# VectorE's preparation of the next layer inside the expert blocks: moved directly behind the copy of each upper product, and cut into finer pieces

**Profiler page.** How to read it: one execution, slowest core, us unless ns; L and a number is a source line. 1 busy time by engine, 2 the same in 40 slices (tenths; PEclk the granted TensorE clock), 3 DMA queues, 4 the chain that set the end, 5 groups by cost and what they waited for, 6 DMA issues and landing times.

```text
span 1865.4 us, 33990 instructions
## 1 busy us (share of the span) xinstructions
PE 1802.0 (97%) x11168; PEld 1535.0 (82%) x11168; DVE 1526.7 (82%) x2591; ACT 1367.8 (73%) x2760; POOL 1226.7 (66%) x1572
## 2 busy tenths in 40 slices
PE   7999999999999999998889999999999999999997
PEld 5888888888888788876777888888888888888876
DVE  8999989999989999974467788887778888888775
ACT  6788878888777787863566777777777777777765
POOL 5676565658765676533456777778777777777731
PEclk9999999999999999999999999999999999999999
DMA  2222332222222122331211000000020000000000
GB/s 62 52 55 49 67 63 55 59 48 60 55 60 51 49 58 52 100 96 39 77 50 53 26 21 9 27 26 26 24 77 15 15 15 15 15 15 10 9 1 23
DMA packets 80876, 78.40 MB, mean 42 GB/s; under 512 B 31328, under 2 KB 55776, under 8 KB 80448
## 3 DMA queue, kind: packets, MB, share of 16 engines
q1 hardware_dynamic: 78208, 71.08, 15.0%
q0 software_dynamic: 2496, 5.15, 0.8%
HBM read 29.19 MB, written 14.50 MB: 23 GB/s over the span
## 4 chain that ended last, share of the span: by engine, by line
PE 82%; DVE 8%; ACT 5%; issue 3%; POOL 1%; another core or an unknown queue 0%; ACTq 0%; DMA 0%; DVEq 0%; POOLq 0%
PE ps_t L676 8%; PE ps_o L686 7%; PE ps_o L687 6%; PE ps_s L737 6%; PE ps_s L738 6%; PE ps_s L2095 5%; PE ps_s L2093 5%; PE ps_s L2094 5%; PE ps_t L2159 3%; PE ps_o L2174 3%; PE ps_o L2176 3%; PE ps_o L2175 3%; DVE a_negmax L2307 2%; PE ps_t L1521 2%; PE ps_s L2608 2%
## 5 line engine op out<-in xcount | busy, mean ns | idle before, releaser
L2307 DVE TENSOR_REDUCE a_negmax<-ps_s 128x1 f32<-128x1024 f32 x256 | 312.1, 1219 | 50.2 <-PE ps_s L2095 47.6
L800 ACT ACTIVATE a_pth<-ps_t 128x512 fp32r<-128x512 f32 x512 | 279.3, 600 | 96.8 <-PE ps_t L676 96.6
L2233 ACT ACTIVATE a_p<-ps_s,a_negmax 128x1024 f32<-128x1024 f32 x256 | 286.5, 1119 | 86.3 <-DVE a_negmax L2307 85.2
L904 DVE TENSOR_REDUCE a_negmax<-ps_s 128x1 f32<-128x1024 f32 x256 | 312.8, 1222 | 32.9 <-PE ps_s L738 22.9
L869 DVE TENSOR_TENSOR a_ptl<-ps_t,a_pth 128x512 fp32r<-128x512 f32 x512 | 327.4, 681 | 12.2 <-ACT a_pth L800 11.8
L980 POOL TENSOR_SCALAR a_p<-a_p,a_rsum 128x1024 f32<-128x1024 f32 x256 | 288.5, 1127 | 54.1 <-POOL a_rsum L976 54.1
L2407 POOL TENSOR_TENSOR a_p<-a_p 128x1024 f32<-128x1024 f32 x128 | 307.1, 2399 | 10.7
L832 ACT ACTIVATE a_p<-ps_s,a_negmax 128x1024 f32<-128x1024 f32 x256 | 288.8, 1128 | 3.3 <-DVE a_negmax L904 3.3
L976 POOL TENSOR_TENSOR a_rsum<-a_sum,minus_one 128x1 f32<-128x1 f32 x256 | 141.2, 552 | 210.5 <-ACT a_p L832 209.9
L676 PEld LDWEIGHTS ps_t<-ident_r,a_pr 128*128 128x128 f32 x2048 | 201.0, 140 | 36.7 <-issue 9.9
L686 PE MATMUL ps_o<-a_pth,a_v 128*128 128x512 f32 x512 | 219.8, 429 | 3.4 <-ACT a_o L810 1.6
(11 more groups left out here) (337 smaller groups left out, 4142.5 us busy)
## 6 DMA issues: line engine op xcount, KB each, us to landing
a_q<-a_kh SPq DMA_DIRECT2D x62, 128.0 KB
a_q<-a_kl SPq DMA_DIRECT2D x62, 128.0 KB
a_kh<-a_kh SPq DMA_DIRECT2D x62, 128.0 KB
a_kl<-a_kl SPq DMA_DIRECT2D x62, 128.0 KB
a_mw_kept<-a_mw SPq DMA_DIRECT2D x8, 384.0 KB, 2.6
a_mw<-a_mw_kept SPq DMA_DIRECT2D x8, 384.0 KB, 3.0
f_raw<-in_ffn_w SPq DMA_DIRECT2D x2, 1408.0 KB, 8.2
f_xs<-f_xs_rows SPq DMA_DIRECT2D x2, 1235.0 KB, 9.3
```

Source lines behind the costliest of these rows:

```text
L904: dve.tensor_reduce(a0_negmax[:, s % 4:s % 4 + 1], ps_s[:, s % 2, :, :], AX.XY, ALU.max, negate=True)\
L2307: dve.tensor_reduce(a1_negmax[:, n % 2, m:m + 1], ps_s[:, m, :, :], AX.XY, ALU.max, negate=True)\
```

**Starting point.**

| | us |
|---|---|
| median of 3 runs | 1869.02 |
| lowest and highest run | 1867.28, 1869.65 |
| the profiled execution's own time | 1867.22 |
| its span, first to last instruction | 1865.4 |

**Task.**

```python
x = x + _layernorm(_L0_attn_ref(_layernorm(x), ...))
x = x + _layernorm(_L0_ffn_ref(_layernorm(x), ...))     # shared expert + 8 experts, the best 2 per token
x = x + _layernorm(_L1_attn_ref(_layernorm(x), ...))    # differential attention, 8 heads
x = x + _layernorm(_L1_ffn_ref(_layernorm(x), ...))
```

```python
w = scores / (jnp.sum(scores, axis=-1, keepdims=True) + 1e-06)
h = jnp.maximum(jnp.einsum('td,edh->teh', flat, ew1) + eb1[None, :, :], 0.0)
eo = jnp.einsum('teh,eho->teo', h, ew2) + eb2[None, :, :]
routed = jnp.einsum('teo,te->to', eo, comb)
```

**Change tried.** On VectorE the pieces of the preparation no longer stand at the end of step n, behind the bias addition of block n-2, but directly behind the copy of block n, ahead of the round's low part and of the bias addition. The splits of what TensorE put into ps_m in step n (`a_am`, `a_neglam`, the turned chunk, the queries) now stand in step n+1. The statistics are cut into their parts, the applications on ScalarE into halves, and the tables have new step numbers. On GpSimd the factors have a table of their own (A1_FACTORS), and the two `a1_keys` stand behind the sends of blocks 39 and 41 (before: 33 and 41). On TensorE the first chunk's turn moves from step 35 to 38 and the first two query products from steps 37 and 38 to 40 and 41; the second turn (43) and the last two query products (44, 45) stay.

```diff
             for n in range(STEPS):
                 if n < BLOCKS:
                     block_pre(n)
+                a1_dve_prepare(dve, n)
                 r = f0_round_at(n + 2)
                 if r is not None:
                     round_lo(r)
...
-                a1_dve_prepare(dve, n)
...
-        A1_COMBINE = {NB + 4: (0, 0), NB + 5: (0, 1), NB + 11: (1, 0), NB + 12: (1, 1)}
-        A1_STATS = {NB + 6: (0, 0), NB + 8: (0, 1), NB + 13: (1, 0), NB + 16: (1, 1)}
-        A1_APPLY = {NB + 7: (0, 0), NB + 10: (0, 1), NB + 15: (1, 0), NB + 18: (1, 1)}
-        A1_TURNS = (NB + 12, NB + 20)
-        A1_QUERIES = {NB + 14: 0, NB + 15: 1, NB + 21: 2, NB + 22: 3}
+        A1_COMBINE = {NB + 4: (0, 0), NB + 5: (0, 1), NB + 8: (1, 0), NB + 9: (1, 1)}
+        A1_STATS = {NB + 6: ((0, 0, 0), (0, 0, 1)), NB + 7: ((0, 0, 2),), NB + 11: ((0, 1, 0), (0, 1, 1)),
+                    NB + 12: ((0, 1, 2), (1, 0, 0)), NB + 13: ((1, 0, 1), (1, 0, 2)),
+                    NB + 17: ((1, 1, 0), (1, 1, 1), (1, 1, 2))}
+        A1_FACTORS = {NB + 5: (0, 0), NB + 10: (0, 1), NB + 11: (1, 0), NB + 15: (1, 1)}
+        A1_APPLY = {NB + 8: ((0, 0, 0),), NB + 9: ((0, 0, 1),), NB + 13: ((0, 1, 0),), NB + 14: ((0, 1, 1),),
+                    NB + 15: ((1, 0, 0), (1, 0, 1)), NB + 19: ((1, 1, 0), (1, 1, 1))}
+        A1_SUMS = (NB + 10, NB + 16)
+        A1_TURNS = (NB + 15, NB + 20)
+        A1_QUERIES = {NB + 17: 0, NB + 18: 1, NB + 21: 2, NB + 22: 3}
+        A1_KEYS_AT = (NB + 16, NB + 18)
...
-            elif n in A1_QUERIES:
-                a1_dve_q(dve, 0, A1_QUERIES[n], ps_m[:, :])
+            elif n - 1 in A1_QUERIES:
+                a1_dve_q(dve, 0, A1_QUERIES[n - 1], ps_m[:, :])
...
-            if n + 2 in A1_STATS:
-                c, i = A1_STATS[n + 2]
+            if n in A1_FACTORS:
+                c, i = A1_FACTORS[n]
                 norm_factors(pool, NORM_F0 + 2 * c + i, x1_par(c, i))
```

More of the change, by code:

```diff
@@ L1908, in a1_act_prepare @@
                 a1_act_q(act, 0, A1_QUERIES[n], ps_m[:, :])
[L1909 to L1912, removed]
+            for c, i, part in A1_APPLY.get(n, ()):
+                x1_apply(act, c, i, part)
         def a1_dve_prepare(dve, n):
@@ L1924, in a1_dve_prepare @@
                     .then_inc(S["a1_lprod_ready"], 1)
-            elif n == A1_AM:
+            elif n - 1 == A1_AM:
                 a1_dve_am(dve, 0, ps_m)
-            elif n == A1_LAM:
+            elif n - 1 == A1_LAM:
                 dve.wait_ge(S["a1_lexped"], 1)
@@ L1930, in a1_dve_prepare @@
                 step(dve.tensor_scalar(a1_neglam[:, :], a1_neglam[:, :], -LAMBDA_INIT, None, ALU.add))
-            elif n in A1_TURNS:
-                c = A1_TURNS.index(n)
+            elif n - 1 in A1_TURNS:
+                c = A1_TURNS.index(n - 1)
                 turn_dve(dve, TURN_F0 + c, c, ps_m[:, :])
-            elif n in A1_QUERIES:
-                a1_dve_q(dve, 0, A1_QUERIES[n], ps_m[:, :])
+            elif n - 1 in A1_QUERIES:
+                a1_dve_q(dve, 0, A1_QUERIES[n - 1], ps_m[:, :])
             if n in A1_COMBINE:
@@ L1939, in a1_dve_prepare @@
                 x1_combine(dve, c, k, 1)
[L1940 to L1946, removed]
+            if n in A1_SUMS:
+                c = A1_SUMS.index(n)
+                x1_sum(dve, c, 0)
+                x1_sum(dve, c, 1)
+            for c, i, part in A1_STATS.get(n, ()):
+                x1_stats(dve, c, i, part)
         def a1_pool_prepare(pool, n):
-            if n + 2 in A1_STATS:
-                c, i = A1_STATS[n + 2]
+            if n in A1_FACTORS:
+                c, i = A1_FACTORS[n]
                 norm_factors(pool, NORM_F0 + 2 * c + i, x1_par(c, i))
-            for c in range(2):
-                if n == list(A1_APPLY)[2 * c + 1]:
-                    a1_keys(pool, c)
+            if n in A1_KEYS_AT:
+                a1_keys(pool, A1_KEYS_AT.index(n))
         def a1_keys(pool, c):
```

**Effect.** About level: a run takes 0.21% less time than it did.

| | before | after |
|---|---|---|
| median, us | 1868.95 (21 runs) | 1865.14 (21 runs) |
| lowest and highest run, us | 1865.60, 1872.31 | 1862.07, 1867.20 |
| the profiled execution's own time, us | 1867.22 | 1863.57 |
| its span, us | 1865.4 | 1861.8 |
| stage from step 31's upper product to the first score, us | 46.18 | 42.70 |

The ratio after to before is 0.9979, with a 95% interval of 0.9973 to 0.9985: the medians lie 3.8 us apart, and the interval says 2.8 to 5.0. The forecast was 1866.3 us, a gain of 2.7.

What follows compares the result with a forecast made beforehand. Waits of TensorE (PE), not any engine's total, bind the preparation stretch: 9.9 us before, 6.6 after by (a) to (g), a gain of 3.3, less 0.6 beside GpSimd, 2.7. Forecast 1866.3 us, range 1863.3 to 1869.0.

Steps and rivals of the forecast that it cites:

- (a): Block 31's lower product waits 1.25 us, since GpSimd's factors for chunk 0's first normalization delay ScalarE's application and relus.
- (b): PE's product of block 35 waits 0.5 us for the low part of the round on VectorE.
- (c): Block 36's lower product waits 1.4 us, since factors for chunk 0's second normalization follow a late VectorE bias addition.
- (d): PE's turn of chunk 0 waits 0.4 us for the other half of the second normalization's application.
- (e): Block 38's relus stand behind relus, the chunk's copy and four tiles on ScalarE: wait 0.85 us.
- (f): Second to fourth query products wait about 0.4 us each for splits, the second turn for four tiles: 1.5 in all.
- (g): The last block's relus still end late, a PE wait of 0.7 us as before.
- allowance beside GpSimd: Price of GpSimd's factors in (a) beside VectorE's last addition of chunk 1: 0.6 us, the middle of 0 to 1.1.
- The load of f_got: First two additions of expert outputs now precede a bias addition; waiting for their load costs at most 0.1 us.
- the 2.03 that was to show a price above the one taken: Sign: GpSimd's factors taking longer than 2.03 us would mean shared reading of SBUF is dearer than taken.
- factors in time: Rival: one-step distances from factors to application suffice, (c), (d), (e) go; gain 5.4 to 6, about 1863.3; chance 0.25.
- the factors' delay count twice: Slower rival: delay of GpSimd's factors counts in both (a) and (c), stopping ScalarE's relus; 1872.7 us, chance 0.04.

Runs made afterwards that it cites:

- the move alone: Kernel before with VectorE's pieces directly behind the copy and the ps_m splits one step later, old tables: median 1867.95 us beside 1868.25, ratio 1.0000.
- the pieces alone: Kernel before with statistics, sums and additions behind the copy, ps_m splits left in place, old tables: median 1866.09 us beside 1867.61, ratio 0.9994.

**Why the prediction held, and where it missed.**

Its mechanism was right for the change as a whole: the waits for copies go, and a part comes back as waits for factors. Its size was too small, 2.7 us where the stage gained 3.48 and the medians 3.8, and the terms say where. The stage's waits after are 42.70 - 36.3 = 6.40, with PE's own work as the prediction had it. By starts they fall to its steps so:

| step | forecast, us | measured, us | where on PE |
|---|---|---|---|
| (a) factors, first normalization | 1.25 | 1.23 | lower product at 946.00 |
| (b) low part of the round | 0.5 | 0.55 | upper product at 949.38 |
| (c) factors, second normalization | 1.4 | 0.94 | lower product at 957.61 |
| (d) turn of chunk 0 | 0.4 | 0.58 | 959.07 |
| (e) relus of block 38 | 0.85 | 0.53 | lower product at 963.02 |
| (f) second turn and query products | 1.5 | 1.75 | 967.29 to 978.25 |
| (g) last block's relus | 0.7 | 0.82 | 981.02 |
| sum | 6.6 | 6.40 | |
| allowance beside GpSimd | 0.6 | in (a) already | |

- **The term that was mis-sized is the allowance of 0.6** for GpSimd's factors beside VectorE's addition. Only the first of the four factor instructions was longer, 0.42 instead of 0.19, beside the addition at 940.95; from the factors' start to ScalarE's it took 2.26 instead of 2.03. These 0.23 are part of the 1.23 of (a), and a shorter way from bias addition to factors (0.54 and 0.99 instead of 0.56 and 1.12) made up for most of them. The middle between 0 and 1.1 was the wrong choice: the measured price lies near the lower end.
- **(c) and (e) were too dear**, by 0.46 and 0.32. For (c), VectorE reached the bias addition of block 33 at 951.97 and not at 952.4, of which 0.14 is the earlier start of the whole stage, and from there to the application it took 3.61, not 3.71; PE alone would have been there 0.1 later than forecast. The small ones, (d), (f) and (g), were too cheap by 0.55 together, so that the sum came out within 0.2; that closeness is luck, as errors of 0.3 to 0.5 cancelled.
- **The load of f_got**: VectorE waited 1.24 for it ahead of the addition at 933.26, where at most 0.1 was allowed. No wait of PE follows from it, so the forecast of the cost held, but not that of the wait.
- **What would show it**: waits for copies, forecast below 1 us, are none. ScalarE's two waits for GpSimd were to be about 2 us each and are 1.54 and 1.59; the lower products behind them wait 1.23 and 0.94, where 1.2 to 1.4 was said. The query products wait 0.46, 0.37 and 0.46, for about 0.4. The four additions take 1.13 to 1.15, for 1.1. The way from factors to application took 2.26, over the 2.03 that was to show a price above the one taken, and yet its 0.23 lie under the 0.6: that sign was set too low.
- **The rivals**: factors in time did not come, nor did the factors' delay count twice; the second chain began sooner than forecast. The gain of 3.8 by the medians still lies just outside the 1 to 3.7 to which the forecast gave 0.62, in the band of the rival (a gain over 3.7, 0.25), without that rival's cause; the interval of 2.8 to 5.0 holds both.
- **What the prediction had not taken apart**: it summed up the change as one. It named the 0.4 of each query product, but not that the delay of the splits, 1.5 us of stage at the new tables, takes back more than the 0.88 that the place gains there; and it counted the keys' 1.47 among the 9.9 us of waits before without saying that this part needs nothing of the move.

What stays open: the differences under some 2 us rest on the stage of one trace for each kernel. Whether the clock falls behind the long wait in every execution of the two kernels that showed it is not known: from 850 to 915 us, ahead of the preparation, the mean granted clock lies between 0.84 and 0.95 in the traces of these kernels. Which of the new step numbers give the 2.6 of the 4.08 that the keys do not, and whether it takes the statistics in parts, was not taken apart; the halves of chunk 0's applications are not needed, as they do better whole and a step later. Whether the turn's 0.85 us can go without handing the wait on was not tried.

**What to carry to other kernels.**

Where in-order queues feed one another over four engines, the number of steps between a piece and what needs it counts as well as the place within a step; here it gave the whole gain by itself. Vary the two apart, and each kind of piece by itself, before crediting a move. Count the chain that a piece starts on the other engines (here bias addition, send, factors, application, relus: 5.8 us from 940.18 to 946.00, or three plain steps of 1.94) and put its consumer that many steps behind; what the critical engine asks for in the very next step must not be put a step later. Look at the clock of the critical engine behind a long wait before pricing that wait: here another 1.4 us were lost behind a wait of 2.5.

**What the runs showed of the hardware.**

A large and a small GpSimd instruction beside VectorE differed more than expected. Beside the keys' subtraction (128x512, 1.27 us) the four additions took 2.60 us instead of 1.13; with the keys elsewhere all 16 instructions took 341 to 348 ns. But beside GpSimd's small power (128x4, 942.62, 1.04 us) VectorE's subtraction with two SBUF inputs ran at 943.25 for 0.16 us and did not wait for the power's end at 943.66 as the trace has it. There the trace does not agree with the exclusion for a whole instruction that the Trainium skill states in "SBUF — State Buffer", section "SBUF: two separate sides"; here the measurement decides.

Behind two long waits TensorE's clock was lower, so that more was lost than their length. Behind the 2.52 us of the move alone and the 2.41 of the pieces alone the granted clock was 0.50 (945 to 948 and 947 to 950 us), and the same instructions took 4.56 and 4.70 us instead of 3.19. Behind the 1.68 of the kernel before it stayed at 1.00. What between these decides, the runs do not show.
